# Register loads of a graph kernel's TensorE program: seven read as eight, twelve read as four and four

## The edit

Two register loads of TensorE's program are changed. In the count stage, the fourth load of a group reads eight registers in place of seven (the eighth is not used; the row has 32 entries a group). In the loop of the edge stage, which runs 204 of the 208 steps, one load of twelve tile numbers at the head of a step becomes a load of four there and another of four ahead of the scatter; the middle four, which were not used, are no longer read.

```diff
                     if i % 8 == 0:
-                        at = load_regs(ET.PE, off_row, gr * SLOTS + i, min(8, GI - i), (SLOTS - 1) * PITCH)
+                        at = load_regs(ET.PE, off_row, gr * SLOTS + i, 8, (SLOTS - 1) * PITCH)
...
-                    tiles = load_regs(ET.PE, t_row, it * BODY + (j - 3) * G, 3 * G, NT - 1)
-                    edge_weights((j - 1) % STEPS, tiles[-G:])
+                    tiles = load_regs(ET.PE, t_row, it * BODY + (j - 1) * G, G, NT - 1)
+                    edge_weights((j - 1) % STEPS, tiles)
                     hidden(j % 2)
-                    scatter0((j - 3) % STEPS, tiles[:G])
+                    tiles = load_regs(ET.PE, t_row, it * BODY + (j - 3) * G, G, NT - 1)
+                    scatter0((j - 3) % STEPS, tiles)
```

## The program it belongs to

```python
# layer 0: edge attention with edge weights from two small perceptrons
w_ij  = mlp2(edge_feats) + mlp2(chi_scalar)
alpha = (q[dst] * w_ij * k[src]).sum(-1) / sqrt(HD) * edge_weight   # 8 heads of 8
x = layernorm(x + segment_sum(alpha * v[src], dst) / 32)
# layer 1: two graph attention layers on the same edges
logits = leaky_relu(alpha_s[src] + alpha_d[dst], 0.2)
a   = softmax of logits over the edges of each dst
out = segment_sum(h[src] * a, dst) + b
x = layernorm(x + out)                                # after the second one
```

## Baseline

| | us |
|---|---|
| median of 3 runs (lowest to highest) | 2732.19 (2727.51 to 2733.28) |
| the profiled execution, its own time | 2733.62 |
| its span in the profile | 2731.8 |
| TensorE (PE) busy | 1919.8 (70%) |
| VectorE (DVE) busy | 1858.9 (68%) |
| GpSimd (POOL) busy | 1695.1 (62%) |
| ScalarE (ACT) busy | 1459.0 (53%) |

### One profiled run, no edit

The page is one execution under the profiler, slowest core; times in us unless marked ns, Lnnn a source line. Parts: engine busy times, 40 slices in busy tenths (PEclk is TensorE's granted clock), DMA queues, the critical chain, the costliest instruction groups (busy, mean ns, idle before and its releaser), DMA issues. The chain is left out here.

```text
span 2731.8 us, 47870 instructions
## 1 busy us (share of the span) xinstructions
PE 1919.8 (70%) x11351; PEld 1045.9 (38%) x11352; DVE 1858.9 (68%) x4115; ACT 1459.0 (53%) x2545; POOL 1695.1 (62%) x1309
## 2 busy tenths in 40 slices
PE   5455566667999999999998636666667365666665
PEld 3233333334666666666666411111111121111122
DVE  4544444444777777777776578888985688888874
ACT  1133333334444445444444138778878278777784
POOL 7588700004777777777777327777778177777774
PEclk6555555557999989999999657887788678877777
DMA  2255544443333333333333512111222202222000
GB/s 57 80 210 206 204 172 169 169 169 113 93 93 93 93 93 94 93 93 94 93 93 93 228 53 84 53 43 74 84 84 85 84 0 84 84 84 84 0 0 12
DMA packets 95715, 265.82 MB, mean 97 GB/s; under 512 B 35822, under 2 KB 59790, under 8 KB 87166
## 3 DMA queue, kind: packets, MB, share of 16 engines
q1 hardware_dynamic: 67486, 206.99, 20.3%
q0 software_dynamic: 28128, 57.66, 8.2%
HBM read 176.68 MB, written 87.86 MB: 97 GB/s over the span
## 5 line engine op out<-in xcount | busy, mean ns | idle before, releaser
L487 POOL DMA_INDIRECT edge_mem<-table,edge_mem x832 | 869.1, 1045 | 584.2 <-DVEq L887 318.1
L528 POOL TENSOR_TENSOR node_mem<-node_mem 128x896 f32<-128x896 f32 x350 | 727.1, 2089 | 200.3 <-ACT node_mem L614 143.2
L623 ACT ACTIVATE ps<-node_mem 128x448 f32<-128x448 f32 x700 | 435.9, 623 | 166.9 <-POOL node_mem L528 93.1
L1028 DVE SCALAR_TENSOR_TENSOR node_mem<-ps,edge_mem 128x448 f32<-128x448 f32 x700 | 407.7, 616 | 166.2 <-ACT ps L623 102.4
L614 ACT ACTIVATE node_mem<-node_mem 128x448 f32<-128x448 f32 x700 | 457.9, 655 | 0.0
L1298 PE MATMUL ps<-node_mem 128*64 128x448 f32 x700 | 292.9, 712 | 174.1 <-DVE node_mem L1028 134.8
L1003 DVE SCALAR_TENSOR_TENSOR ps<-edge_mem,node_mem,ps 128x448 f32<-128x448 f32 x672 | 415.2, 679 | 0.0
L1298 PE MATMUL ps<-node_mem,x 128*64 128x448 f32 x700 | 284.3, 703 | 170.4 <-DVE node_mem L1028 132.0
L1181 PE MATMUL ps<-node_mem 128*128 128x100 bf16 x1612 | 248.1, 273 | 163.2 <-issue 156.9
L1208 PE MATMUL ps<-edge_mem,node_mem 128*128 x2496 | 318.1, 203 | 58.3 <-PEq L1201 31.2
L560 ACT COPY edge_mem<-ps 128x400 f32<-128x400 f32 x416 | 169.9, 530 | 338.1 <-PE ps L1181 338.1
(11 more groups left out here) (218 smaller groups left out, 2177.0 us busy)
## 6 DMA issues: line engine op xcount, KB each, us to landing
c_dram<-edge_mem SPq DMA_DIRECT2D x52, 1600.0 KB, 5.7
edge_mem<-c_dram SPq DMA_DIRECT2D x14, 5600.0 KB, 15.9
node_mem<-ds_dram SPq DMA_DIRECT2D x104, 256.0 KB
node_mem<-attrs SPq DMA_DIRECT2D x836, 12.0 KB
edge_mem<-table,edge_mem POOLq DMA_INDIRECT x832
table<-edge_mem SPq DMA_DIRECT2D x5, 320.0 KB, 3.9
x<-x SPq DMA_DIRECT2D x1, 768.0 KB
out<-edge_mem SPq DMA_DIRECT2D x1, 768.0 KB
```

What stands on the lines that cost most here:

```text
L487: g.indirect_dma_start(ring[:, i % RING, :], None, table, bass.IndirectOffsetOnAxis(src_e[:, i:i + 1], 0)).then_inc(g_sem[q % 4], 16)
L528: g.tensor_tensor(t_s[:, k % 3, :, :], t_s[:, k % 3, :, :], n_s[:, bb % 2, :, :], ALU.subtract).then_inc(sub_done, 1)
L623: a.activation(e_ps(k)[:, h, :], t_s[:, k % 3, h, :], ACT.Exp, bias=as02[:, h, hi:hi + 1], scale=0.8).then_inc(exp_done, 1)
L1028: v.scalar_tensor_tensor(by_win(p_s[:, k % 2, h, :]), by_win(e_ps(k)[:, h, :]), BIG, cblk[bb % NS3][:, :, hi, :], ALU.min, ALU.mult).then_ ...
```

## Timing with the edit

New time over old: 0.9668, so faster.

The changed kernel takes 2640.46 us, the median of 4 runs (2638.62 to 2641.53), against 2731.39 us of 4 runs before: a ratio of 0.9668, 95% interval 0.9651 to 0.9685, or 91 us less. The forecast was 2592 us, with 2550 to 2625 as its range. The direction was right and the size was not.

A forecast was written before the change was run, and what follows sets the result against it. The prediction took the count stage's loop of TensorE and ScalarE, with the issue gap behind the load of seven, to set the group's period. Sum: 140 - 10 + 5 + 5 = 140 us, giving 2592 us, range 2550 to 2625.

The forecast's parts named there:

- TensorE and ScalarE take turns: Count stage: ScalarE's eight copies last 3.27 us, then it waits 6.27 us for the matmuls; a group takes 9.54 us.
- the gap ahead of the fourth load's matmuls: Count stage: TensorE idles 2.93 us there with no releaser but issue; issue gaps make 156.9 us over 52 groups.
- a load of eight would leave about 0.25 us of the gap: Count stage: eight registers read at once leave about 0.25 us, saving 2.7 us a group, 140 us in 52 groups.
- the 6.8 us that the forecast had: Count stage: the new period of a group after the change, about 6.8 us.
- the store might end next, worth 10 us: Count stage: stores take 5.7 us to landing, one after another, close to the new period; some late, 10 us taken off.
- a busier TensorE might get a higher clock, 5 us: Count stage: granted clock 0.50 may rise and matmuls get faster; worth up to 40 us, counted as 5.
- the forecast 85%: Count stage: TensorE would be busy about 85% of the stage in place of 60%.
- the edge stage would give 5 us: Edge stage: a load of four in place of twelve wins little of 58.3 us idle ahead of L1208; 5 us counted.
- The rival: Edge stage: two loads put up to 1.7 us into each of 204 steps, 347 us, about 2940 us; slower 0.04.

## Review

### Why the prediction was right about the cause and wrong about the size

The main cause of the 91 us is the load of seven registers, read as eight: with that half alone the kernel took 79 us less, 2649.99 in place of 2728.54. The kernel took 2640.46 us where 2592, within 2550 to 2625, was forecast. In nearly every group of the count stage this load stood on the path between ScalarE's copies, and it took 3.4 us; the load of eight that replaces it takes 1.8 us there.

- **That TensorE and ScalarE take turns, and that the gap ahead of the fourth load's matmuls lies in the loop that sets a group's period: right.** TensorE's idle time that waits for nothing visible ("issue") fell from 156.9 to 69.0 us in the count stage, its wait at the head of a group rose from 34.3 to 42.2, and the difference, 80.0 us, is what the count stage lost (500.2 to 420.2).
- **That a load of eight would leave about 0.25 us of the gap, so 2.7 us a group and 140 us in all: this step failed.** The price was taken from the gap of 0.22 us behind the second and third load (idle time of the weight load, held against 2.93 us of the matmuls; the weight load's own gap there was 3.09). What stayed was 1.33 us a group (69.0 us in 52), and with 0.15 us more at the head of the group 1.54 us were saved, 80 us in 52 groups. The second and third load of a group run while the DMA engines are idle and take 0.59 us, mostly covered by matmuls already in the queue. The fourth runs while the store of the group before moves 1,600 KB at about 400 GB/s, and then a load of eight takes 1.77 us. With the store cut to a thirty-second, the same load at the same place took 0.59 us and a group with it 6.73 us, which is the 6.8 us that the forecast had. So the price was right for a quiet moment and was used for a busy one. The 0.15 us at the head has the same cause: in the shorter group the first load came to lie under the store too, at 1.02 us in the median in place of 0.59.
- **That the store might end next, worth 10 us: the wrong role.** The traces show no group held up by a store that landed late: with the change SyncE waits for the store before, and then still for ScalarE's last copies (94.2 us in 49 waits), and the idle time ahead of ScalarE's copies, 258.1 us, is all put down to TensorE. The store costs time while it runs, through the register loads. Moving the fourth load up behind the third took the count stage from 420.2 to 413.5 us only: in every other group the first and the fourth load both still ran under the store, at 1.4 to 2.0 us each.
- **That a busier TensorE might get a higher clock, 5 us: it did not.** Busy time rose from about 60% to 72% of the count stage, not to the forecast 85%, and the granted clock stayed at 0.50, the lower of its two levels, 1.2 GHz. With the store cut to a thirty-second TensorE was busy 302 of 365 us, 83%, and the clock still stayed at 0.50.
- **That the edge stage would give 5 us: right in kind.** It gave 10.4 us in the trace, and 7 us with that half alone. One load of 0.85 us at the head of a step became two of 0.335, of which the second lies behind the long hidden-layer matmul; idle time ahead of the first matmuls of a step fell from 58.3 to 46.4 us. Half a microsecond saved at the head of each of 204 steps would be about 105 us, so most of it had been covered already.
- **The rival, that four registers are read one by one at 0.42 us each: wrong.** Four take 0.335 us together. The 0.42 us came from dividing a load of seven that was slow for its size and for the store at once.

The Trainium skill's page "SBUF — State Buffer", section "SBUF: two separate sides", says that the engines' side of SBUF and the DMA side can't contend with each other. For TensorE's register loads these traces do not bear that out: 0.59 us with the DMA engines idle, 1.77 us with them full of the store. Through which of the two sides a register load reads, no run here shows. What was overlooked could have been read beforehand, in the source view of the loading line: seven registers took 1.07 us in the first group, ahead of any store, and 3.43 us later, at a DMA share of 0.03 and of 1.00.

Two views of the changed kernel, for the point on the store: the waits of SyncE's queue over the count stage (us in total, times, longest; L357 is the register load ahead of a store, which waits for ScalarE) and the page's row of ScalarE's copies (busy, mean ns | idle before, releaser):

```profile
SPq L414 <- DMA c_dram<-edge_mem: 255.1, 47, 7.5
SPq L357 <- ACT edge_mem L560: 94.2, 49, 2.3
...
L560 ACT COPY edge_mem<-ps 128x400 f32<-128x400 f32 x416 | 169.9, 533 | 258.1 <-PE ps L1181 258.1
```

What stays open: why seven and ten registers cost more than eight and twelve; whether it is the reading of SBUF or the way to it that the store slows down; and whether any transfer that fills the DMA engines would do the same, or only one that reads SBUF as this store does. None of these was tried.

### What to carry to other kernels

A register load has a duration in the trace, in the source view of its line, and it has to be priced at the moment at which it runs: the same load of eight took 0.59 us in a quiet moment and 1.77 us under a store. Of the sizes seen, four, eight and twelve were cheap and seven and ten were dear; check also what the DMA engines do when the load stands on the critical path. Where a transfer follows the work that a load delays, a shorter loop brings the two together: here it put the first load of a group under the store, and moving the fourth load ahead freed every other group only. Taking the loads out of that stretch altogether would be the next thing to try; no run here did.

### What the runs showed of the hardware

- A load of registers by TensorE took 0.335 us for four, 0.59 for eight and 0.85 for twelve, about 0.26 us for each four more; but 1.06 for seven and 1.08 for ten. These are the only sizes of a load by TensorE that were seen.
- With the DMA engines full of a store of 1,600 KB at about 400 GB/s, the load of eight took 1.77 us (3.0 times) and that of seven 3.43 us (3.2 times). With gathers at a DMA share of 0.41 and 108 GB/s in place of the store, the load of eight took 0.59 us. At the 92 GB/s of the edge stage, with a DMA share of 0.36, loads of four kept within 0.33 to 0.35 us.
